# Adaptive layer norm block with attention and a quantised FFN: weight groups over two head pairs, a third scaled-output buffer

### What does this kernel compute?

```python
mod = (_silu(c) @ wmod).reshape(B, 6, 1, -1)
sa, ca, ga, sb, cb, gb = (mod[:, i] for i in range(6))
ga = (2 * (ga >= 0) - 1) * jnp.maximum(jnp.abs(ga), 0.25)     # gb likewise
h = _layernorm(x) * (1 + ca) + sa
x = x + ga * attention(h, w_qkv, w_o)            # softmax(q k^T / sqrt(128)) v, then w_o
h = _layernorm(x) * (1 + cb) + sb
x = x + gb * ffn(h)
# ffn: qlinear(silu(qlinear(h, wq_gate, s_gate)) * qlinear(h, wq_up, s_up), wq_down, s_down)
# qlinear(x, wq, scale) = x @ ((wq - 128) * scale[:, None]).T
...
values = jnp.einsum('bhqk,bhkd->bhkd', probs, v)     # a sum of probabilities over q, times v
```

### What does the change do?

The gate and up weight groups are now taken slot block by slot block (both column halves of slots 0 to 3, then 4 to 7, then 8 to 10) instead of half by half, and the down weights in three groups of two tiles, where they had three and a last one of one tile each. Before, ten groups stood at steps 6 to 24 of the first pair; now six stand at steps 6, 7, 16, 22, 24 and 30 of the first pair and three at steps 8, 14 and 16 of the last. Only the first two go through the `y` banks, the others through the bank `misc`. The conversions move from steps 4 to 9 to steps 9 to 21. The raw slots lie in the upper end of `attn`, and `attn` is zeroed in three parts (steps 15, 24 and 31) and not in one at step 15. `ysc` has a third buffer, used for tile 7 of a phase, and the waits on its reuse are written for that. In all pairs but the last, the scaling of tile 0 of the second phase moves from step 19 to just before the exponential of step 20, and GpSimd's addition of it by a step too; the schedule of the `y` matmuls is capped at three tiles at the step after.

```diff
--- before.py
+++ after.py
@@ -94,7 +94,8 @@
             load = goal - done[t - 1] + sum(other.get(u, 0) for u in range(t, end + 1))
             n = max(0, -(-load // (end - t + 1)) - other.get(t, 0))
 
-            done[t] = min(done[t - 1] + n, 3 if t == M1_EV else goal) if t < end else goal
+            most = 3 if t == M1_EV else 3 * YM if t == YSUM[phase] + 2 else goal
+            done[t] = min(done[t - 1] + n, most) if t < end else goal
         return done
 
     YDONE = [y_schedule(phase) for phase in range(2)]
@@ -141,7 +142,7 @@
         prob = sb("prob", [P, 4, S])
         psumw = sb("psumw", [P, 2, S])
         praw = sb("praw", [P, 2, BANK])
-        ysc = sb("ysc", [P, 2, 2 * D])
+        ysc = sb("ysc", [P, 3, 2 * D])
         wraw = sb("wraw", [P, 3, DC, 2 * DH])
         woraw = sb("woraw", [P, 2, D])
         wqkh = [sb(f"wqkh{a}", [P, 2, DC, DH], F32R) for a in range(2)]
@@ -178,15 +179,15 @@
 
         wmod = [m.rearrange("p (c n) -> p c n", c=DC) for m in (prob[:, 0, :], psumw[:, 1, :])]
         gtmp = wraw[:, 0:2, :, :].rearrange("p w c n -> p (w c n)")
-        htmp = [attn[:, NT - TB:NT, :].rearrange("p (a t) d -> p a (t d)", a=2),
+        htmp = [attn[:, 0:TB, :].rearrange("p (a t) d -> p a (t d)", a=2),
                 gtmp.rearrange("p (a n) -> p a n", a=2)]
-        xn_praw, xn_ysc = (m[:, :, :].rearrange("p a n -> p (a n)").rearrange("p (t d) -> p t d", t=TB)
+        xn_praw, xn_ysc = (m[:, 0:2, :].rearrange("p a n -> p (a n)").rearrange("p (t d) -> p t d", t=TB)
                            for m in (praw, ysc))
         xn_prob = prob[:, 3, :].rearrange("p (t d) -> p t d", t=TB)
         scbc = woraw[:, :, :].rearrange("p a n -> p (a n)").rearrange("p (c b n) -> p c b n", c=DC, b=B)
         wgate = gates[:, :, :, :]
-        wgu_f = attn[:, 0:GU, :]
-        wgu_i = attn[:, 0:GU, :].bitcast(I32)
+        wgu_f = attn[:, NT - GU:NT, :]
+        wgu_i = attn[:, NT - GU:NT, :].bitcast(I32)
         wd_i = wdraw[:, :, :].bitcast(I32)
         acth = qk[:, 0, 0:3, :].rearrange("p a n -> p (a n)").rearrange("p (k n) -> p k n", k=HK)
         actl = qk[:, 1, 0:3, :].rearrange("p a n -> p (a n)").rearrange("p (k n) -> p k n", k=HK)
@@ -274,13 +275,21 @@
 
 
 
-        ffn_banks = [("gu", c, s, min(4, GU - s)) for c in range(DC) for s in range(0, GU, 4)]
-        ffn_banks += [("dn", k, min(2, HF - k), P) for k in range(0, HF, 2)] + [("dn", HF, 1, P)]
-
-
-        FFN_AT = dict(enumerate((6, 7, 8, 10, 11, 12, 14, 16, 22, 24)))
-        FFN_OF = {t: k for k, t in FFN_AT.items()}
-        FFN_Y = 2 * -(-GU // 4)
+        ffn_banks = [("gu", c, s, min(4, GU - s)) for s in range(0, GU, 4) for c in range(DC)]
+        ffn_banks += [("dn", k, 2) for k in range(0, HK, 2)]
+
+
+        FFN_GU = DC * -(-GU // 4)
+        FFN_Y = DC
+        FFN_AT = dict(enumerate((6, 7, 16, 22, 24, 30, 8, 14, 16)))
+        ZERO_AT = {15: (0, 9, 2), 24: (9, 13, 4), 31: (13, 16, 6)}
+
+        def ffn_of(t, first, last):
+
+            if not (first or last):
+                return None
+            return next((k for k, at in FFN_AT.items() if at == t and (k < FFN_GU) == first), None)
+
         GATE_AT = (3, 5)
         assert len(ffn_banks) == len(FFN_AT) and DC == 2
 
@@ -290,7 +299,7 @@
 
         MOD_AT = 9
         T_FIRST = 7
-        CONV_AT = {0: (0, 1), 1: (2, 3), 4: (4,), 5: (5, 6, 7), 6: (8, 9), 7: (10,), 8: (11,), 9: (12,)}
+        CONV_AT = {0: (0, 1), 1: (2, 3), 9: (4,), 10: (5,), 11: (6,), 12: (7,), 17: (8,), 18: (9,), 19: (10,), 20: (11,), 21: (12,)}
 
         BEHIND = YSUM[1] + 1
 
@@ -302,9 +311,20 @@
         TSUM_AT = {STEPS - 5: 0, STEPS - 3: 1}
         assert len(RESID_AT) == TB and max(RESID_AT) < STEPS
 
+        def ysc_at(i):
+
+            return 2 if i == QT - 1 else i % 2
+
         def gu_bank(n, half):
 
             return four[2 * ((n + 1) % 2) + half]
+
+        def through_misc(t, first, last):
+
+            if not first and t < QT:
+                return FFN_GU
+            ks = range(FFN_Y, FFN_GU) if first else range(FFN_GU, len(FFN_AT)) if last else ()
+            return max((k + 1 for k in ks if FFN_AT[k] < t), default=0)
 
         def ffn_psum(k):
 
@@ -315,9 +335,9 @@
             if bank[0] == "gu":
                 _, c, s, n = bank
                 return P, n * P, wguh[:, c, s * P:(s + n) * P], wgul[:, c, s * P:(s + n) * P]
-            _, k, n, rows = bank
-            return (rows, n * D, wdh[0:rows, k:k + n, :].rearrange("p k d -> p (k d)"),
-                    wdl[0:HR if k == HF else P, k:k + n, :].rearrange("p k d -> p (k d)"))
+            _, k, n = bank
+            return (P, n * D, wdh[:, k:k + n, :].rearrange("p k d -> p (k d)"),
+                    wdl[:, k:k + n, :].rearrange("p k d -> p (k d)"))
 
         qkv_v = w_qkv_d.rearrange("(c p) (w n) -> w p c n", p=P, w=3)
         wo_v = w_o_d.rearrange("(h d) n -> d h n", d=DH)
@@ -435,8 +455,8 @@
                 t = b * QT + i
                 pool.wait_ge(y_scaled, n + 1)
                 if i == 0:
-                    pool.wait_ge(attn_zero, 1)
-                scaled = ysc[:, i % 2, :] if scaled is None else scaled
+                    pool.wait_ge(attn_zero, 1 if isinstance(n, int) and n < QT else len(ZERO_AT))
+                scaled = ysc[:, ysc_at(i), :] if scaled is None else scaled
                 for a in range(2):
                     if a:
                         pool.wait_ge(y_added, n * 2 + 1)
@@ -518,14 +538,18 @@
                         split_wo(p)
                     if t in WQK_AT and not last:
                         split_wqk(p + 1, WQK_AT.index(t))
-                    if first and t == YRANGE[1][0]:
-
-                        pool.wait_ge(ffnw_mm, FFN_Y)
-                        nc.gpsimd.memset(attn[:, :, :], 0.0).then_inc(attn_zero, 1)
+                    if first and t in ZERO_AT:
+
+                        a, b, done = ZERO_AT[t]
+                        pool.wait_ge(ffnw_mm, done)
+                        nc.gpsimd.memset(attn[:, a:b, :], 0.0).then_inc(attn_zero, 1)
                     if t == 0 and not first:
 
                         y_add(y_count(p, 0) - 1, QT - 1, 0)
-                    for phase, tile in y_scales(t, last):
+                    tiles = y_scales(t, last)
+                    if not last and t in (BEHIND - 1, BEHIND):
+                        tiles = [] if t < BEHIND else y_scales(t - 1) + tiles
+                    for phase, tile in tiles:
                         if not (first and phase == 0):
                             y_add(y_count(p, phase) + tile, tile, 1 - phase)
                     if last and t in RESID_AT:
@@ -623,10 +647,13 @@
 
                     act.wait_ge(sums_done, sums + (i > 0))
 
-                if out is None and (not isinstance(n, int) or n >= 2):
-                    act.wait_ge(y_added, n * 2 - 2)
+                later = not isinstance(n, int) or n >= QT
+                if out is None and i == QT - 1 and later:
+                    act.wait_ge(y_added, n * 2 - 10)
+                elif out is None and i < QT - 1 and (later or n >= 2):
+                    act.wait_ge(y_added, n * 2 - (6 if later and i == 1 else 2))
                 bank = ybank[i % 2] if bank is None else bank
-                out = ysc[:, i % 2, :] if out is None else out
+                out = ysc[:, ysc_at(i), :] if out is None else out
                 for a in range(2):
                     last = nc.scalar.activation(out[:, a * D:(a + 1) * D],
                                                 bank[:, a * D:(a + 1) * D], ACT.Copy,
@@ -682,12 +709,12 @@
                               .then_inc(gate_read, 1)
                     if first and t in HT_AT:
                         hT_block(0, *HT_AT[t])
-                    if first and t - 1 in FFN_OF:
-                        k = FFN_OF[t - 1]
+                    k = ffn_of(t - 1, first, last)
+                    if k is not None:
                         rows, cols, hi, _ = ffn_views(ffn_banks[k])
                         act.wait_ge(ffnw_mm, k + 1)
                         nc.scalar.activation(hi, ffn_psum(k)[0:rows, 0:cols], ACT.Copy).then_inc(ffnw_hi, 1)
-                    if last or t != BEHIND:
+                    if last or t not in (BEHIND - 1, BEHIND):
                         scale_tiles(p, t, first, last)
                     for c, at in enumerate((M0_EV, M1_EV)):
                         if t == at:
@@ -707,6 +734,8 @@
                     if t in WQK_AT and not last:
                         split_wqk(p + 1, WQK_AT.index(t))
 
+                    if not last and t == BEHIND:
+                        scale_tiles(p, t - 1, first, last)
                     act.wait_ge(max_done, p * STEPS + t + 1)
                     if not (first and t < 4):
                         act.wait_ge(acc_done, p * STEPS + t - 3)
@@ -923,7 +952,7 @@
                     pe.wait_ge(wvo_lo, p * WVO + 1)
 
                 if first:
-                    pe.wait_ge(ffnw_split, FFN_Y - 1 + c)
```

(58 more changed lines are left out.)

### What did one profiled run look like?

The page is one execution under the profiler, slowest core; times in us unless marked ns, Lnnn a source line. Parts: engine busy times, 40 slices in busy tenths (PEclk is TensorE's granted clock), DMA queues, the critical chain, the costliest instruction groups (busy, mean ns, idle before and its releaser), DMA issues. The chain is left out here.

```text
span 888.4 us, 14012 instructions
## 1 busy us (share of the span) xinstructions
PE 866.6 (98%) x4138; PEld 716.9 (81%) x4138; DVE 760.6 (86%) x1013; ACT 685.7 (77%) x1664; POOL 558.0 (63%) x474
## 2 busy tenths in 40 slices
PE   5999999999999999999999999999999999999998
PEld 4877888888888888888888888888888787778887
DVE  6799888988888988888898889898988999987755
ACT  4777888888888888888888888888888788843332
POOL 4964756766577657676757566755776594863222
PEclk9999999999999999999999999999999999999999
DMA  9110001000100000000100010001000000000001
GB/s 279 32 51 1 0 1 37 13 1 1 36 12 0 1 25 23 0 0 1 47 0 0 1 48 0 0 1 36 12 0 1 1 1 0 1 1 13 18 19 48
DMA packets 18584, 16.99 MB, mean 19 GB/s; under 512 B 3552, under 2 KB 17760, under 8 KB 18528
## 3 DMA queue, kind: packets, MB, share of 16 engines
q1 hardware_dynamic: 18528, 16.40, 6.0%
HBM read 14.30 MB, written 2.10 MB: 18 GB/s over the span
## 5 line engine op out<-in xcount | busy, mean ns | idle before, releaser
L864 PE MATMUL score<-qk 128*128 128x512 f32 x1536 | 401.1, 396 | 1.1 <-ACT prob L716 0.5
L1215 DVE TENSOR_REDUCE nmax<-score 128x1 f32<-128x1024 f32 x256 | 311.6, 1217 | 84.7 <-PE score L864 81.3
L864 PEld LDWEIGHTS score<-qk 128*128 128x128 f32 x1536 | 280.5, 188 | 60.8 <-ACT prob L716 6.3
L716 ACT ACTIVATE prob<-score,nmax 128x1024 f32<-128x1024 f32 x256 | 283.8, 1109 | 50.4 <-DVE nmax L1215 49.9
L1226 DVE SCALAR_TENSOR_TENSOR psumw<-prob,rz,psumw 128x1024 f32<-128x1024 f32 x224 | 311.7, 1392 | 0.2
L430 POOL TENSOR_TENSOR qk<-praw,qk 128x512 fp32r<-128x512 f32 x124 | 195.2, 1574 | 174.5 <-ACT qk L603 174.5
L443 POOL TENSOR_TENSOR attn<-attn,ysc 128x256 f32<-128x256 f32 x240 | 234.5, 980 | 64.5 <-ACT ysc L631 54.7
L600 ACT ACTIVATE praw<-proj 128x512 f32<-128x512 f32 x126 | 75.5, 600 | 59.0 <-PE proj L834 57.3
L631 ACT ACTIVATE ysc<-ybank,colsum 128x256 f32<-128x256 f32 x240 | 99.6, 468 | 10.5 <-POOL attn L443 8.2
L834 PE MATMUL proj<-hTh,wqkh 128*128 128x512 f32 x252 | 99.5, 395 | 2.2 <-DVE hTl L1154 2.2
L879 PE MATMUL ybank<-mvoh,hTh 128*128 128x512 f32 x248 | 97.2, 392 | 1.7 <-ACT ysc L631 1.1
(11 more groups left out here) (179 smaller groups left out, 1035.4 us busy)
## 6 DMA issues: line engine op xcount, KB each, us to landing
wraw<-in_L_attn_w_qkv SPq DMA_DIRECT2D x24, 256.0 KB, 3.0
woraw<-in_L_attn_w_o SPq DMA_DIRECT2D x8, 256.0 KB, 2.7
out<-attn SPq DMA_DIRECT2D x16, 128.0 KB, 1.7
x<-in_L_attn_x SPq DMA_DIRECT2D x3, 512.0 KB, 7.3
wdraw<-in_L_ffn_wq_down SPq DMA_DIRECT2D x1, 704.0 KB, 4.6
attn<-in_L_ffn_wq_gate SPq DMA_DIRECT2D x1, 640.0 KB, 8.9
attn<-in_L_ffn_wq_up SPq DMA_DIRECT2D x1, 640.0 KB, 6.1
prob<-in_L_wmod SPq DMA_DIRECT2D x1, 512.0 KB, 4.1
```

Of the source, the lines that this page charges most:

```text
L716: nc.scalar.activation(prob[:, t % 4, :], score[t % 2][:, :, :], ACT.Exp, bias=nmax[:, t % 4:t % 4 + 1], scale=1.0, accum_out=zsum[:, t % ...
L864: last = nc.tensor.matmul(score[buf][:, h, :], st[:, tile], mov[:, h * BANK:(h + 1) * BANK], start=n == 0, stop=n == 2)
L1215: nc.vector.tensor_reduce(nmax[:, t % 4:t % 4 + 1], score[t % 2][:, :, :], AX.XY, ALU.max, negate=True).then_inc(max_done, 1)
```

### How long did it take before?

| | |
|---|---|
| time, median of 3 runs | 890.53 us (890.43 to 891.16) |
| the profiled execution's own time | 890.2 us |
| its span in the trace | 888.4 us |
| TensorE busy (PE) | 866.6 us, 98% |
| VectorE busy (DVE) | 760.6 us, 86% |
| ScalarE busy (ACT) | 685.7 us, 77% |
| GpSimd busy (POOL) | 558.0 us, 63% |
| granted TensorE clock | 1.0 |

### Faster or slower?

Run time stayed within half a per cent, down by 0.26%.

The changed kernel takes 888.45 us (median of 14 runs, 887.69 to 889.33) against 890.74 us (median of 14 runs) for the kernel before in the same comparison: a ratio of 0.9974 with a 95% interval of 0.9967 to 0.9982, so 2.3 us less, between 1.6 and 2.9. The profiled execution took 889.26 us with a span of 887.4 us; the one of before took 890.2 us with a span of 888.4 us.

What follows compares the result with a forecast made beforehand. The prediction took TensorE, busy 98% of the span, as the bound, with gains only where it idles. Its terms summed as 890.5 - 2.7 - 0.3 + 0.9 = 888.4 us, with a range of 886.3 to 890.5.

Steps and rivals of the forecast that it cites:

- That TensorE bounds the kernel and only its idle time can be won: Whole kernel: TensorE is busy 98% of the span, full in the inner pairs; the first pair idles 3.33 us over 40 to 100 us.
- The wait for GpSimd's conversions goes: First pair: one microsecond of a transpose waiting for conversions goes, since the group at step 7 needs only four early slots.
- 2.7 us of waiting back in the first pair: First pair, 40 to 100 us: 2.7 of TensorE's 3.33 us of idle time were expected back.
- VectorE's backlog: First pair: the rest of the idle time follows it; five groups leave between steps 8 and 14, some 3.2 us of VectorE work.
- TensorE's own work doesn't change: First and last pair: TensorE does the same transposes, three groups of them now in the last pair.
- 0.9 us of new waits in the last pair: Last pair: three groups add 1.9 us to a full VectorE; half, 0.9 us, was taken as new TensorE idle time.
- the unfavourable case: Slower kernel: 1.9 us lost in the last pair, 2.1 us by scaling, only 2.0 gained in the first: 892.5 us.
- The third buffer and the later scaling win 0.3 us: Inner pairs: little to win, as TensorE has hardly any idle time there; 0.3 us.
- The sum: Whole kernel: 890.5 - 2.7 - 0.3 + 0.9 = 888.4 us; chance of faster by over 0.2% 0.57.

### Why was the prediction right, and where its terms were off?

**The measured outcome and its main cause.** The change saves 2.3 us (ratio 0.9974, 0.9967 to 0.9982) because work leaves the first head pair where TensorE waited for others: in the traces that pair gets 3.87 us shorter. A run with the groups in their new places and everything else as before has both effects (4.59 us won in the first pair, 2.79 lost in the last) and took 889.46 us (ratio 0.9983, 0.9973 to 0.9992). With four VectorE subtractions of 128x512 put back into the first pair, and the subtraction of the second group moved there from step 8 to step 13, but no transpose, copy or conversion, 1.87 us of the 3.87 went and the time was that of the kernel before (ratio 1.0000, 0.9990 to 1.0009). The last pair, which takes three groups over, gets 2.77 us longer; in a run with all nine groups in the first pair it took as long as before (0.07 us less).

**That TensorE bounds the kernel and only its idle time can be won: right.** It was busy 98% of the span before and after, and pairs 1 to 6 began and ended with the same lead, 3.80 and 3.74 us.

**The wait for GpSimd's conversions goes: right.** A group now at step 7 needs only slots converted at steps 0 and 1. The wait view has 1.0 us for it; by the starts of the matmuls the two waits were 0.75 and 0.58 us, 1.33 together, and none is left.

**2.7 us of waiting back in the first pair: right in size, by another path.** The pair won 3.87 us, of which twelve transposes, at 0.09 us each, are 1.07; 2.8 us are left, 0.4 of them for the slower starts behind a group (four groups fewer at 0.11 us, see below) and some 2.4 for waits. The split was not as forecast. VectorE's backlog had cost some 2.0 us at steps 16 to 18, more than the 0.64 and 0.49 us of the idle column: TensorE's row stays "busy" for 0.39 us per matmul while matmuls follow one another every 0.23, so each wait is 0.16 us longer in starts than in idle time, and one of 0.23 us at step 17 shows none at all. That VectorE made these waits is in part argued: in the run with its subtractions put back, 0.84 us came back at steps 16 and 18, and 1.16 at step 14, where the kernel before had no wait. The wait for the modulation, counted as backlog, stayed (0.8 us before, 0.9 after). And about 1.0 us was given back at step 22, where TensorE waits for a scaled head output; with the two `ysc` buffers, the old place of the scaling and the old schedule that wait was absent and the first pair won 4.59 us:

```profile
90.89 0.39 PE L908 MATMUL ybank<-mvoh,hTl 128*128 128x512 f32 x1
92.16 0.50 PE L908 MATMUL ybank<-mvoh,hTh 128*128 128x512 f32 x1 [0.89 <-ACT ysc L658]
92.50 0.60 PE L980 MATMUL misc<-ident,attn 128*128 128x128 f32 x4
```

This is TensorE's timeline of the changed kernel at step 22; the matmul that should start at 91.12 us starts at 92.16.

**TensorE's own work doesn't change: right in the sum, and it hid two terms.** Twelve transposes of the down weights left the first pair and entered the last, 1.07 us each way (before they stood in four groups, two of two tiles and two of one; now in three of two tiles). A group also makes the scores of the next step start up more slowly: 1.47 us where they take 1.36, 0.11 us, in every trace.

**0.9 us of new waits in the last pair: the step that missed.** Three more subtractions of 0.64 us on a full VectorE were to cost half of their 1.9 us. The pair got 2.77 us longer: 1.06 us are the twelve transposes, 0.34 the slower starts behind them, and 1.36 us are waits: 0.26 us at step 10, 0.26 at 12, 0.47 at 18 and 0.42 at 20, less 0.05 regained later. Against 0.9 stand thus 1.7 us, near the 1.9 of three full subtractions that I had kept for the unfavourable case. Halving them because VectorE may fall a step behind before TensorE waits had no number behind it, and it overlooked that the row sums have no such slack: they take the accumulate of the last tile, VectorE's latest product. That holds for steps 10 and 18. TensorE and VectorE in the changed kernel at step 18:

```profile
738.43 0.39 PE L908 MATMUL ybank<-mvoh,hTl 128*128 128x512 f32 x1
739.10 0.63 PE L930 MATMUL misc<-ident,psumw 128*128 128x128 f32 x4 [0.28 <-issue]
```

```profile
735.95 1.20 DVE L1244 TENSOR_REDUCE nmax<-score 128x1 f32<-128x1024 f32 x1
737.07 0.41 DVE L1285 TENSOR_TENSOR wdl<-misc,wdh 128x256 fp32r<-128x256 f32 x1
737.40 0.40 DVE L1289 TENSOR_TENSOR wdl<-misc,wdh 64x256 fp32r<-64x256 f32 x1
737.74 1.27 DVE L1255 SCALAR_TENSOR_TENSOR psumw<-prob,rz,psumw 128x1024 f32<-128x1024 f32 x1
```

The accumulate ends at 739.01 us and the transposes of `psumw` start at 739.10, 0.67 us after the matmul before them where 0.23 is usual; the trace names "issue", but the end of the accumulate fits. The group's subtraction, 0.67 us in two parts, stands between the maximum and that accumulate. At steps 12 and 20 the row sums start on time and the scores behind them are late, since they wait for ScalarE's exponential: at step 12 they start 0.61 us behind the transposes, where 0.36 is usual. TensorE at step 20, where the kernel before has 0.52 us from transposes to scores:

```profile
743.73 0.60 PE L930 MATMUL misc<-ident,psumw 128*128 128x128 f32 x4
744.63 1.66 PE L893 MATMUL score<-qk 128*128 128x512 f32 x6 [0.30 <-ACT prob L745]
```

That exponential stands in ScalarE's order behind the row sums and the exponential of step 18, which began at 740.23 us, 0.69 us idle for a maximum that stood behind the late accumulate; from there to these scores it is 4.40 us, as in the kernel before (4.39). So the lateness of VectorE came to TensorE through ScalarE here; this is read from the two traces.

That VectorE's load makes the waits, and not that of ScalarE's copies, is borne out by three runs: doubling ScalarE's copies of the three groups (1.8 us) lengthened the pair by 0.04 us; taking 3.9 us of other VectorE work out of it shortened it by 1.59 us, of which 0.51 are the waits at steps 10 and 12 and 1.05 a wait at step 8 that the kernel before has as well; doubling VectorE's subtractions (1.9 us) lengthened step 18 by 0.61 us. That last run lengthened the pair by only 0.65 us in all, so VectorE is not a plain bound either; the section on the hardware says why. No run removed the waits at steps 18 and 20.

**The third buffer and the later scaling win 0.3 us: not settled.** In the two traces pairs 1 to 6 differ by 0.06 us. With that part taken out the kernel took 889.46 us (ratio 0.9983, 0.9973 to 0.9992), 1.0 us more than with it (0.8 by the ratios, with overlapping intervals), although its first pair was 0.72 us better.

**The sum.** It was -2.7 - 0.3 + 0.9 = -2.1 us, and the runs gave -2.3. The traces' own terms give -3.87 + 0.06 + 2.77 = -1.04 us, which is what their spans show (888.4 and 887.4). The other 1.3 us lie between single executions and medians: five kernels with identical code in pairs 1 to 6 drifted against the trace before by -0.95 to +1.16 us over these pairs. So the forecast's mechanism held, its term for the last pair was half of the truth, and the sum came out close partly since that miss is set off in the medians by something that the traces don't resolve.

### What carries over to other kernels?

Where the bound engine is full in the middle of a kernel, moved work can pay only where it idles, here at the edges. Such work should be placed by the tightest consumer of the engine that it loads: a reader of that engine's latest product (here the row sums) waits at once, while a late maximum passes through the exponential and reaches TensorE a step or two later. Two groups through one bank need a step between them: in consecutive steps each cost 0.5 to 0.6 us of idle time here. For changes of 1 to 2 us in 890, count starts of a recurring instruction in both traces instead of idle time in fixed stretches, and leave the total to medians.

### What did the runs show of the hardware?

The accumulate on VectorE (one form, 128x1024, `prob` and `psumw` read from SBUF) has a minimum of 1265 ns, a median of 1277 and a maximum of 2422 in the kernel before:

```profile
L1226 DVE SCALAR_TENSOR_TENSOR psumw<-prob,rz,psumw x224: 1265/1277/2422, 35.5 to 777.0; 128x1024 f32<-128x1024 f32 x112
```

The long ones overlap GpSimd's instructions, and their length follows what is left of the one that is running when they begin: 2.02 us for one that began 0.94 us before a GpSimd instruction ended, 1.44 us for the same one begun 0.36 us before it (713.40 - 712.46 and 713.08 - 712.72 us; GpSimd's instruction ran 0.33 us earlier in the second trace). Both are that remainder plus 1.08 us. In the trace of the kernel before, 76 accumulates began with 0.25 to 1.12 us of a GpSimd instruction left, and every one of them took the remainder plus 1.08 us, within 0.02; the 29 that no GpSimd instruction overlaps took at most 1.28. Two accumulates of the changed kernel began under a `memset` of GpSimd with 1.41 and 0.78 us of it left, and took 1.27 and 1.28 us; two more began within 0.02 us behind the start of a GpSimd instruction and took 1.27. This is the first under a `memset`:

```profile
70.67 2.03 POOL L545 MEMSET attn<- 128x2304 f32 x1
71.29 1.27 DVE L1255 SCALAR_TENSOR_TENSOR psumw<-prob,rz,psumw 128x1024 f32<-128x1024 f32 x1
```

So VectorE work put in front of an accumulate that would begin under such an instruction is partly free. The Trainium skill says, in "SBUF — State Buffer", section "Who interferes with whom", that a VectorE instruction with two SBUF inputs contends with a GpSimd instruction that reads SBUF; the traces agree: the later start was the shorter accumulate, 1.44 against 2.02 us, and a `memset`, whose row names no tile that it reads, lengthened none. The maximum, which reads PSUM, keeps 1.19 to 1.23 us over 700 to 760 us in both traces. That the contention causes the difference was read from these overlaps; no run took GpSimd's work away.
